# A selective-scan block in a small language-model tower: u*D scaled by ScalarE and added by transposes, a fourth of the odd units' products replaced by scaled rows, and the copy of y moved

## The edit

ScalarE multiplies u by D in place (three passes for each group) and TensorE adds the result by transposes, in units 4 to 7 of the group, not 2 to 5; the diagonal matrices of D are gone. In odd units (the second direction) the last of the four token blocks of the second state is scaled by ScalarE into a buffer of its own and transposed, so that its diagonal is neither stored, loaded nor used. ScalarE's copy of y is issued between the second and third of the scaled rows of unit 2, not between the first and second channel block of that unit's exponentials.

```diff
-        skip = sb("skip", [P, DB, P])
+        x_s = cut([DI])
+        def by_diagonal(u):
+            return TG - u % 2
...
             def store_diagonals(u):
                 g, pair, d = unit_of(u)
-                sp.dma_start(diagonals(u), bt[:, TG * g:TG * (g + 1), NS * d + PAIR * pair + 1],
+                sp.dma_start(diagonals(u), bt[:, TG * g:TG * g + by_diagonal(u), NS * d + PAIR * pair + 1],
...
             def load_diagonals(u):
-                sp.dma_start(b_diag[u % D_BUFS].rearrange("p t c -> p (t c)"), images[u % IMAGES]).then_inc(s_diag_ld[u % D_BUFS], 16)
+                n = P * by_diagonal(u)
+                sp.dma_start(b_diag[u % D_BUFS].rearrange("p t c -> p (t c)")[:, 0:n], images[u % IMAGES, :, 0:n]).then_inc(s_diag_ld[u % D_BUFS], 16)
...
-            act.wait_ge(s_dm, 1)
-            act.wait_ge(s_ident, 1)
-            for blk in range(DB):
-                last = a.activation(skip[:, blk, :], ident[:], ACT.Copy, scale=d_merged[:, blk:blk + 1])
-            last.then_inc(s_skip, 1)
...
+                col = NS * d + PAIR * pair
                 for t in range(TG):
-                    col = NS * d + PAIR * pair
+                    if t == 2 and g and u % UG == 2:
+                        keep_y(g - 1)
                     last = a.activation(x_t[u % 2][:, t, :], dtu_t[g % 2][d][:, t, :], ACT.Copy, scale=bt[:, TG * g + t, col:col + 1])
+                if by_diagonal(u) < TG:
+                    last = a.activation(x_s, dtu_t[g % 2][d][:, TG - 1, :], ACT.Copy, scale=bt[:, TG * g + TG - 1, col + 1:col + 2])
                 last.then_inc(s_x_t, 1)
...
+            def times_d(g, blk):
+                if blk == 0:
+                    act.wait_ge(s_dm, 1)
+                    act.wait_ge(s_dtu, 2 * (g + 1))
+                a.activation(u_all[g][:, blk, :], u_all[g][:, blk, :], ACT.Copy, scale=d_merged[:, blk:blk + 1]).then_inc(s_us, 1)
...
                 for blk in range(DB):
-                    if g and u % UG == 2 and blk == 1:
-                        keep_y(g - 1)
...
                 if u + 1 < NU:
                     scale_x(u + 1)
+                if 0 < r <= DB:
+                    times_d(g, r - 1)
...
-                for t in range(TG):
+                if by_diagonal(u) < TG:
+                    transpose(ps[:, bank + 1, P * (TG - 1):P * TG], x_s[:, cols], P)
+                for t in range(by_diagonal(u)):
                     last = mm(ps[:, bank + 1, P * t:P * t + P], dtu_t[g % 2][d][:, t, cols], b_diag[u % D_BUFS][:, t, :], start=True, stop=True)
...
-                    mm(y_ps[:, P * c:P * c + P], u_all[g][:, blk, P * t:P * t + P], skip[:, blk, :], start=False, stop=True,
-                       skip_group_check=True)
+                    transpose(y_ps[:, P * c:P * c + P], u_all[g][:, blk, P * t:P * t + P], P, start=False)
...
-                    if 2 <= r < 2 + TG:
-                        skip_term(g, r - 2)
+                    if 4 <= r < 4 + TG:
+                        if r == 4:
+                            pe.wait_ge(s_us, DB * (g + 1))
+                        skip_term(g, r - 4)
```

More of the change, by code:

```diff
@@ L140, in build @@
         y_sq = sb("y_sq", [P, TILES])
-        ARENA = 44544
+        ARENA = 44928
         arena = sb("arena", [P, ARENA])
@@ L293, in build @@
         images = nc.dram_tensor("diagonals_of_b", (IMAGES, P, TG * P), FP32, kind="Internal").ap()
+        def by_diagonal(u):
+            return TG - u % 2
         def diagonals(u):
-            return bass.AP(images.tensor, (u % IMAGES) * P * TG * P, [[TG * P + 1, P], [P, TG]])
+            return bass.AP(images.tensor, (u % IMAGES) * P * TG * P, [[TG * P + 1, P], [P, by_diagonal(u)]])
         ps = ctx.enter_context(nc.psum_tensor("ps", [P, 8, 512], FP32))
@@ L357, in build @@
         s_dt = sem("dt_ready")
-        s_skip = sem("skip_diagonals_ready")
+        s_us = sem("u_times_d_ready")
         s_dm = sem("merged_skip_weights_ready")
@@ L1701, in skip_term @@
                     c = t * DB + blk
-                    mm(y_ps[:, P * c:P * c + P], u_all[g][:, blk, P * t:P * t + P], skip[:, blk, :], start=False, stop=True,
-                       skip_group_check=True)
+                    transpose(y_ps[:, P * c:P * c + P], u_all[g][:, blk, P * t:P * t + P], P, start=False)
             for i in range(2, TG + 2):
                 first_dtu_transposes(i)
-            pe.wait_ge(s_skip, 1)
             LAG = 3
```

## What the kernel has to compute

```python
def step(h, xs):                     # one token
    d_t, u_t, B_t, C_t = xs
    dA = jnp.exp(d_t[..., None] * A)
    h = dA * h + (d_t * u_t)[..., None] * B_t[:, None, :]
    y = jnp.einsum('bdn,bn->bd', h, C_t)
    return (h, y)
# for each direction
y = selective_scan(u, dt, A, Bm, Cm)
return y + u * D_skip
# then
y = merge_w[0] * y_f + merge_w[1] * y_b
y = layernorm(y, gamma_out, beta_out) * jax.nn.silu(z)
```

## Where the time went without the edit

| | |
|---|---|
| median of 3 runs | 876.63 us |
| the profiled execution: its own time, its span | 873.56 us, 871.8 us |
| TensorE busy (share of the span) | 779.1 us (89%) |
| VectorE busy | 706.2 us (81%) |
| ScalarE busy | 594.0 us (68%) |
| GpSimd busy | 524.9 us (60%) |
| 192 scans (L908) | 426.1 us recorded busy, 2281 ns each, 17.3 us idle ahead of them |
| TensorE's share of the chain that ended last | 66% |

### Profiler output for the unedited kernel

The page is one execution under the profiler, slowest core; times in us unless marked ns, Lnnn a source line. Parts: engine busy times, 40 slices in busy tenths (PEclk is TensorE's granted clock), DMA queues, the critical chain, the costliest instruction groups (busy, mean ns, idle before and its releaser), DMA issues.

```text
span 871.8 us, 16677 instructions
## 1 busy us (share of the span) xinstructions
PE 779.1 (89%) x6072; PEld 703.9 (81%) x6073; DVE 706.2 (81%) x863; ACT 594.0 (68%) x1047; POOL 524.9 (60%) x339
## 2 busy tenths in 40 slices
PE   2899869999989999899999899997957999999990
PEld 0333338999979999899999899996846999999990
DVE  4786999999989999898999899999756555555554
ACT  1577999889979789977899798963332444444422
POOL 6030007999979999979999799991002444444420
PEclk9999979999999999999999999999855999999996
DMA  3423027686977877968868688785620111111106
GB/s 79 103 81 80 7 49 195 158 221 166 216 217 188 212 226 160 255 162 186 251 150 220 175 199 233 171 209 204 208 110 14 48 43 45 45 44 42 41 23 226
DMA packets 90660, 123.44 MB, mean 142 GB/s; under 512 B 51440, under 2 KB 60168, under 8 KB 90600
## 3 DMA queue, kind: packets, MB, share of 16 engines
q1 hardware_dynamic: 79944, 93.69, 36.3%
q0 software_dynamic: 8352, 27.07, 15.9%
q10 hardware_dynamic: 2304, 1.87, 0.6%
HBM read 100.55 MB, written 22.05 MB: 141 GB/s over the span
## 4 chain that ended last, share of the span: by engine, by line
PE 66%; DVE 18%; POOL 7%; ACT 4%; issue 3%; DMA 1%; ACTq 0%; DVEq 0%; POOLq 0%; SPq 0%
PE ps L1532 25%; PE ps L1679 14%; PE ps L1861 9%; PE ps L1844 6%; POOL arena L659 6%; DVE arena L908 6%; PE ps L1849 4%; PE ps L1565 2%; PE ps L1568 1%; DVE arena L871 1%; DVE arena L855 1%; PE ps L1778 1%; DVE arena L864 1%; PE ps L1752 1%; PE ps L1702 1%
## 5 line engine op out<-in xcount | busy, mean ns | idle before, releaser
L659 POOL TENSOR_TENSOR arena<-arena 128x1024 f32<-128x1024 f32 x192 | 394.4, 2298 | 114.0 <-DVE arena L908 110.8
L908 DVE TENSOR_TENSOR_SCAN arena<-arena,ps 128x1024 f32<-128x1024 f32 x192 | 426.1, 2281 | 17.3 <-PE ps L1679 15.6
L1532 PE MATMUL ps<-ident,arena 128*128 128x128 f32 (+3 forms) x2626 | 342.8, 278 | 49.9 <-DVE arena L747 16.1
L1532 PEld LDWEIGHTS ps<-ident,arena 128*128 128x128 f32 (+3 forms) x2626 | 296.5, 142 | 71.4 <-issue 24.9
L1351 ACT ACTIVATE arena<-arena,neg_a 128x510 f32<-128x510 f32 x384 | 241.4, 709 | 0.1
L663 POOL DMA_INDIRECT arena<-x_rows,arena x39 | 37.8, 969 | 153.5 <-DVE arena L1075 73.7
L1679 PE MATMUL ps<-arena,ln_in 128*128 128x128 f32 x768 | 102.6, 277 | 0.0
L1679 PE MATMUL ps<-arena 128*128 128x128 f32 x768 | 102.3, 277 | 0.0
L1679 PEld LDWEIGHTS ps<-arena,ln_in 128*128 128x128 f32 x768 | 94.6, 194 | 0.0
L1679 PEld LDWEIGHTS ps<-arena 128*128 128x128 f32 x768 | 94.0, 193 | 0.0
L1861 PE MATMUL ps<-arena,ln_in 128*128 x468 | 82.7, 327 | 0.8 <-DVE arena L1106 0.8
(11 more groups left out here) (215 smaller groups left out, 849.3 us busy)
## 6 DMA issues: line engine op xcount, KB each, us to landing
arena<-b_rows SPq DMA_DIRECT2D x64, 512.0 KB, 4.9
arena<-diagonals_of_b SPq DMA_DIRECT2D x64, 256.0 KB, 4.6
arena<-ws SPq DMA_DIRECT2D x16, 576.0 KB, 7.2
arena<-wf POOLq DMA_DIRECT2D x16, 576.0 KB, 8.9
arena<-hf POOLq DMA_DIRECT2D x16, 576.0 KB, 8.3
summed_first<-arena SPq DMA_DIRECT2D x8, 576.0 KB, 4.4
summed_second<-arena SPq DMA_DIRECT2D x8, 576.0 KB, 5.4
arena<-summed_second SPq DMA_DIRECT2D x8, 576.0 KB, 6.1
```

Of the source, the lines that this page charges most:

```text
L659: g_.tensor_tensor(state[i % STATES], state[i % STATES], c_bc[u % C_BUFS], ALU.mult).then_inc(s_mul, 1)
L908: v.tensor_tensor_scan(o, a, x, 0.0, ALU.mult, ALU.add).then_inc(s_scan, 1)
L1532: return mm(o, src, ident[at:at + parts, at:at + parts], start=start, stop=True, is_transpose=True, skip_group_check=True)
```

## Timing with the edit

Faster: a run takes 0.63% less time than it did.

The changed kernel takes 872.16 us (median of 8 runs, 868.82 to 873.86), the kernel before 876.82 us in the same series (8 runs, 875.33 to 879.34): a ratio of 0.9937, 95% interval 0.9919 to 0.9955. The medians lie 4.7 us apart; by the ratio the gain is 5.5 us, where 13.6 us were forecast. 872.16 lies just beyond the end of the range.

The account below looks back on a forecast made before the run. The prediction took three nearly full engines, TensorE, VectorE and ScalarE, to bound the loop, its chain mostly through TensorE. Gains of 14 (scan waits) + 5 (copy of y) - 5 (ScalarE) = 14 us gave 863 us, range 856 to 872.

Parts of the forecast that it names:

- its largest term: In the scan loop: about 14 us of scan waits for TensorE over 192 scans, most of which should go.
- 16.3 us off TensorE: In the state loop: 144 products become transposes, at 0.113 us saved each, 16.3 us less TensorE.
- The scans that wait for TensorE lose 11.6 us in 380 us: In the scan loop: waits of about 14 us over 192 scans; most should go, but no more.
- I count 5 of it: At the copy of y: it ends 6.9 us earlier over three copies, 5 us counted as gain.
- the 6.9 that the prediction started from: At the copy of y: moved ahead, it ends about 2.3 us earlier, three times, 6.9 us.
- I take 5 us: In the scan loop: 5 us lost to ScalarE's 24 us of added scalings and passes.
- the late decays that it named: In the scan loop: with ScalarE busy 96 to 98 us in 100, decays and scaled rows sometimes come late, 5 us.
- The rival: In the scan loop: ScalarE becomes the limit, its 24 us fall wholly on the scans, about 884 us; no separate chance given.

## Looking back

### Why some 5 us came and not 13.6

The main cause: the whole gain is the earlier copy of y, for which VectorE waits 0.4 us instead of 7.2 when it alone is moved, and the 144 products that became transposes bring, together with the work that they put on ScalarE, nothing that the runs can tell. With only the copy moved, the kernel before took 0.9927 of its time (95% interval 0.9904 to 0.9951), 872.34 us; with the whole change 0.9937 (0.9919 to 0.9955), 872.16 us. With the whole change but the copy at its old place it took 1.0037 (1.0020 to 1.0055), more than before. The prediction was wrong by its largest term. Point by point, where an item is the work for one scan and a group the 48 scans of a quarter of the tokens:

- A transpose at 0.109 us for a product at 0.222, 144 times, 16.3 us off TensorE. These are the pitches of the chain before, and they are a count: the recorded busy time of TensorE in the scan loop fell by 10.9 us. The Trainium skill (Perfetto Trace Analysis, "Transposes") says that a logical transpose should use the transpose mode and not a standard product. The rows agree that it is the cheaper of the two, 0.109 against 0.222 us.
- "The scans that wait for TensorE lose 11.6 us in 380 us, about 14 over 192 scans; most of that should go." This step failed. Waits put down to TensorE did fall, from 15.6 to 9.2 us over all scans, but the scans' idle time as a whole was 17.3 us before and 18.1 us after. The waits for TensorE were counted as if TensorE alone ended them, and as if no other engine stood right behind it. Three engines did:
  - VectorE itself. Before, the last twelve scans of a group follow each other at 2.21 us (26.52 us for the twelve, in the row below), while TensorE needs 2.20 us for an item (1.31 + 0.89). Where TensorE has neither products of the skip term nor transposes of dt\*u beside its items, the scans before had no wait to give back; what was taken off TensorE there is lost.
  - GpSimd. In each of the first three groups it forms two products dt\*u, of about 3.2 us each, between the products of the states with C that TensorE adds up. After the change TensorE's additions waited 1.92 us for GpSimd in one place of the second group, and the scans stood 1.94 us; before, the same additions waited 0.51 us. With dt\*u cut to 128 of 1,536 elements, the changed kernel fell from 0.9937 to 0.9827, by 9.6 us. So GpSimd is a limit of the changed loop. But it holds the loop with all products in the odd units (those of the second direction) as well: there the same cut took it from 0.9920 to 0.9834. With GpSimd out of the way, the swap of products for transposes in the odd units was still worth little: 0.9827 with it, 0.9834 without, and 2.7 us of the scan loop in the traces where 10.9 us came off TensorE.
  - ScalarE, in the first group. Its three multiplications of u by D and the extra scaled rows stand ahead of the scaling of the expert's slow weights, for which GpSimd waited 3.5 us with the states' products queued behind. TensorE then stood 3.65 us for GpSimd, and its granted clock was 0.50 from 166 to 168 us and 0.66 from 168 to 170: the next twelve transposes and eight products took 3.91 us, not 2.20. The first group took 124.8 us, and 120.8 with the copy alone moved. Without the multiplications by D it took 1.8 us less, with all products in the odd units and so without the extra scalings 2.2 us less. The Trainium skill (TensorE: Matmul & The Clock Gate, the table at its head) states that GpSimd's queue is strictly first in, first out; the trace agrees, the state's product started only after those 3.5 us and the issue of the transfers behind them.
- "I count 5 of it" for the copy of y. In the changed kernel the wait fell from 7.2 to 2.3 us, so the number held, but not for the reason given, that the last sum of y may not be ready at the new place. ScalarE did not stand idle ahead of these three copies, and with the copy moved alone their wait fell from 7.2 to 0.4 us, nearly the 6.9 that the prediction started from. What took part of it back is the extra scaled row of unit 1, put ahead of the copy by the same change: with the extra scalings undone the wait was 0.4 us.
- "I take 5 us" for ScalarE's 24 us. Counted against the copy alone, the first group is 3.9 us longer (0.6 us of it at its copy) and the waits for the other two copies are 1.3 us longer in sum, 5.3 us by the traces: near the forecast, though at other places than the late decays that it named, so the nearness is luck.
- The rival, that ScalarE's 24 us fall wholly on the scans and the time is 884 us, did not come true.

The row of VectorE's timeline before, on which the pitch of the scans rests:

```profile
340.63 26.52 DVE L908 TENSOR_TENSOR_SCAN arena<-arena,ps 128x1024 f32<-128x1024 f32 x12 [0.24 <-PE ps L1679]
```

Against the kernel with the copy alone moved, the traces close the sum: the whole change lengthens the first group by 3.9 us (120.8 to 124.8), shortens the second and third by 0.4 us each (114.0 to 113.6), and the last by 2.4 us (101.5 to 99.1). The last group has no product dt\*u on GpSimd, and there the lighter TensorE does show. In sum that is 0.7 us more, which the timed runs do not tell from nothing.

What stays open: the skip term's 48 products were not put back alone. The kernel that has the moved copy and the skip term by transposes, but all products in the odd units, took 0.9920, and the copy alone 0.9927, so they are worth no more than the measurement is uncertain. Nor was dt\*u cut short in the kernel before, so what GpSimd holds there is not measured.

### What to carry to other kernels

A wait that is put down to an engine is worth, at most, the distance to the next engine behind it: before counting it as gain, look at what that engine's partners do in the same microseconds, and at the pitch of the waiting engine where it doesn't wait. Where three or four engines are over 90% busy, moving one short instruction that two engines wait for (here one copy, three times) can bring more than taking 16 us off the busiest of them. And when a change has several parts, time the smallest alone: here it was the whole gain, and the rest was cost and gain that cancelled.

The Trainium skill (Perfetto Trace Analysis, "Identifying the Most-Contended Engine") warns that TensorE's matmul busy share is not a good measure of how near it is to its limit; the trace agrees, at 95.87 us of 100 it looked like the limit, and a lighter TensorE left it at 95.13.

### What the runs showed of the hardware

The 32 small products behind the routing (of tokens to experts) took 7.35 us in the profiled execution before and 10.60 us in the one after, with nothing changed in that stage. The granted clock differs, 0.80 against 0.50 from 655 to 660 us, by the stretches of 5 us, before and then after:

```profile
650.00:655.00 5.00, 4.11 (x19) 2.27 (x19) 4.45 (x20) 2.34 (x4) 0.00 (x0) 0.54 0.00 0
655.00:660.00 5.00, 5.00 (x27) 5.00 (x26) 4.83 (x10) 1.52 (x2) 0.00 (x0) 0.80 0.00 0
660.00:665.00 5.00, 4.34 (x39) 3.54 (x37) 4.13 (x7) 0.00 (x0) 0.00 (x0) 0.50 0.00 0
```

```profile
650.00:655.00 5.00, 5.00 (x16) 5.00 (x17) 4.83 (x12) 1.52 (x2) 0.00 (x0) 0.50 0.00 0
655.00:660.00 5.00, 5.00 (x17) 5.00 (x16) 4.09 (x4) 0.00 (x0) 0.00 (x0) 0.50 0.00 0
```

0.50 is the lower level, 1.2 GHz, and 0.80 over five microseconds a part of them at 2.4 GHz. In the other six profiled executions the same products took 8.0 to 10.6 us, and the lower the mean clock over them, the longer: 7.97 us at 0.67, 8.52 at 0.63, 10.60 at 0.50. So some 3 us of a run's time in this kernel hang on whether the clock rises in a stage of a few microseconds; that is more than half of the gain measured here, and in the pair of traces before and after (871.8 and 872.1 us) it took 3.25 of the loop's 6.2 us away. The Trainium skill (TensorE: Matmul & The Clock Gate, "What's actually happening") describes the lower clock as the default that activity releases; the rows of before agree as far as TensorE was busy 1.08 us of the ten from 640 to 650 us, at 0.50, and the clock rose only within the products. The rows of after do not: TensorE was busy in all ten from 650 to 660 us, and the clock stayed at 0.50.

The clock fell in the scan loop too, in some executions and not in others. In the first group of the changed kernel TensorE stood 3.65 us and the clock behind was 0.50; with the multiplications by D gone, a wait of 1.92 us in the second group was followed by 0.50 from 286 to 288 us, while the same wait of 1.92 us in the changed kernel left the clock at 1.00.

The second surprise is how a wait is named: a gap of 1.96 us ahead of one scan of the third group was put down to ScalarE's exponentials, while with the multiplications by D gone the same gap, of 1.95 us, was put down to TensorE, and shortening GpSimd's product took it away. The engine named last need not be the one to speed up.
